# A new order of operations in all five queues of a cross-attention stage, with its stacked rows packed

**Profiler page.** One profiled execution on the slowest core, in us unless ns is written; L12 is line 12 of the kernel. 1 busy time (PEld: TensorE's weight loads), 2 busy tenths in 40 slices (PEclk: granted clock), 3 DMA queues, 4 the chain that ended last, 5 costly groups with the idle time before them and its releaser, 6 DMA issues. The chain is left out here.

```text
span 1357.3 us, 24150 instructions
## 1 busy us (share of the span) xinstructions
PE 1170.1 (86%) x7888; PEld 982.7 (72%) x7888; DVE 937.8 (69%) x2148; ACT 471.1 (35%) x1139; POOL 195.5 (14%) x178
## 2 busy tenths in 40 slices
PE   3577777887776699999999999999937999999998
PEld 2466666676654678787878787878726788888887
DVE  5646666666753766666666666666649988898897
ACT  2234344343433323232323232323224344344343
POOL 4212322223221320000000000000035200000000
PEclk9778999888988899999999999999969999999999
DMA  6655666666551310101010101010248466756753
GB/s 128 116 94 123 118 106 134 116 131 114 116 111 53 125 38 10 49 21 37 20 37 21 37 22 36 22 36 22 92 169 286 166 226 227 232 193 224 222 188 116
DMA packets 148161, 147.12 MB, mean 108 GB/s; under 512 B 48364, under 2 KB 143232, under 8 KB 147072
## 3 DMA queue, kind: packets, MB, share of 16 engines
q1 hardware_dynamic: 148096, 146.27, 41.5%
HBM read 106.37 MB, written 15.65 MB: 90 GB/s over the span
## 5 line engine op out<-in xcount | busy, mean ns | idle before, releaser
L1357 PE MATMUL ps<-c_ow,c_wh 128*128 (+1 forms) x896 | 322.0, 403 | 35.8 <-DVE c_wl L1306 35.8
L1054 DVE SCALAR_TENSOR_TENSOR b_vacc<-ps,b_gate,b_vacc 112x128 f32<-112x128 f32 x896 | 246.4, 344 | 129.9 <-ACT b_vacc L955 82.2
L1358 PE MATMUL ps<-c_ow,c_wl 128*128 (+1 forms) x896 | 253.8, 283 | 0.0
L1357 PEld LDWEIGHTS ps<-c_ow,c_wh 128*128 128x128 f32 x896 | 171.4, 191 | 80.6 <-issue 37.9
L1135 PE MATMUL ps<-v_hi,b_x2v 128*112 128x512 f32 x640 | 210.9, 398 | 0.0
L524 DVE TENSOR_REDUCE a_nm<-ps 112x2 f32<-112x750 f32 x128 | 119.8, 936 | 131.3 <-PE ps L655 129.6
L1288 ACT CAST c_wh<-ps 128x512 fp32r<-128x512 f32 x224 | 130.9, 587 | 196.3 <-DVE ps L1312 163.1
L1312 DVE TENSOR_TENSOR ps<-c_cx,c_gb 128x512 f32<-128x512 f32 x224 | 171.0, 786 | 17.3 <-DMA c_gb<-gscr 17.1
L400 ACT ACTIVATE a_pf<-ps 125x448 f32<-125x448 f32 x192 | 101.8, 539 | 213.4 <-PE ps L682 213.0
L1358 PEld LDWEIGHTS ps<-c_ow,c_wl 128*128 128x128 f32 x896 | 172.4, 192 | 0.0
L1306 DVE TENSOR_TENSOR c_wl<-ps,c_wh 128x512 fp32r<-128x512 f32 x224 | 153.6, 688 | 24.0 <-ACT c_wh L1288 15.5
(11 more groups left out here) (154 smaller groups left out, 1736.1 us busy)
## 6 DMA issues: line engine op xcount, KB each, us to landing
c_gb<-gscr SPq DMA_DIRECT2D x56, 1024.0 KB, 5.0
a_kst<-a_kh SPq DMA_DIRECT2D x64, 188.0 KB
cscr<-b_cs SPq DMA_DIRECT2D x32, 224.0 KB, 2.5
c_stage<-in_ow SPq DMA_DIRECT2D x7, 1024.0 KB, 9.2
c_cx<-cscr SPq DMA_DIRECT2D x7, 1024.0 KB, 5.7
a_cst<-in_ctxT SPq DMA_DIRECT2D x16, 376.0 KB, 4.2
a_kst<-a_kl SPq DMA_DIRECT2D x32, 188.0 KB
v_lo_full<-in_vw SPq DMA_DIRECT2D x16, 320.0 KB, 3.6
```

What stands on the lines that cost most here:

```text
L1054: ins = v.scalar_tensor_tensor(out=vacc[:, h], in0=PS[0:S, u % 4, k * P:(k + 1) * P], scalar=gate[:, G * odd + h, e:e + 1], in1=vacc[:, h] ...
L1357: mm(PS[:, 4 + 2 * slot + i], wh[q][:, e, r], ow[:, he], start=(first and e == 0), stop=False, skip_group_check=True)
L1358: m = mm(PS[:, 4 + 2 * slot + i, 0:D], wl[q][:, e, r], ow[:, he, 0], start=False, stop=False, skip_group_check=True)
```

**Starting point.**

| | us |
|---|---|
| median of 3 runs | 1360.74 (1359.55 to 1361.03) |
| the profiled execution | 1359.2 |
| its span | 1357.3 |
| TensorE matmuls busy | 1170.1 (86%) |
| TensorE weight loads busy | 982.7 (72%) |
| VectorE busy | 937.8 (69%) |
| ScalarE busy | 471.1 (35%) |
| GpSimd busy | 195.5 (14%) |

**Reference program.**

```python
def _L0_xcond_ref(query, key, value, tau, delta, Wq, bq, Wk, bk, Wv, bv, Wo, bo):   # H = 16 heads, DK = 16
    q = _split_heads(query @ Wq.T + bq)
    k = _split_heads(key @ Wk.T + bk)
    v = _split_heads(value @ Wv.T + bv)
    scores = jnp.einsum('bhqd,bhkd->bhqk', q, k)
    scores = scores * tau[:, :, None, None] + delta[:, None, None, :]
    scores = scores / jnp.sqrt(jnp.asarray(DK, scores.dtype))
    p_attn = jax.nn.softmax(scores, axis=-1)
    x = jnp.einsum('bhqk,bhkd->bhqd', p_attn, v)
    x = x.transpose(0, 2, 1, 3).reshape(query.shape[0], -1, H * DK)
    return x @ Wo.T + bo

# x is (16, 112, 256), ctx_1024 is (16, 375, 256)
x = x + _L0_xcond_ref(_layernorm(x, axis=-1), ctx_1024, ctx_1024, condB_tau[:, None], fside_BxS2_0, ...)
x = x + _L0_ffn_ref(_layernorm(x, axis=-1), ...)
```

**Change tried.**

1. The 50 rows of the second head half follow directly on the 50 of the first (they began at row 64 before), so `scores` contracts over 100 rows, not 114, and `scores_t` over 104, not all 128. `kst` is no longer cleared, and of `qst` only 104 rows are.
2. The step lists of all five engines have a new order. The first scores of batch b+2 stand at the end of step b (before: in the middle of the next step's unit 1). Key stacks and query stack alternate in SyncE's list, the doubling copy of the maxima is an operation of its own, and GpSimd's list runs over the steps from -2 on.
3. In the prologue x is loaded first, the norm and the split of `wk` come ahead of delta's, the biases `bv` and `bo` have a semaphore of their own, and VectorE's clearing is shorter.

The diff, with the old step lists (printed above) left out:

```diff
-ROW_M = 64 + ROW_D + 2
-ROWS_S = ROW_M
+HALF_ROWS = ROW_D + 2
+ROW_M = 2 * HALF_ROWS
+ROWS_T = ROW_M + 4
...
+        def on(b, work, *args):
+            if has(b):
+                work(b, *args)
...
             def stack_k(b, half):
...
-                else:
-                    sp.wait_ge(s[f"zeros{b}"], 2)
-                    if half == 0:
-                        fixed_rows(b)
+                elif half == 0:
+                    fixed_rows(b)
                 slot = kst[b % 3]
                 for j, part in enumerate((kh, kl, kh)):
-                    r = 64 * half + DK * j
+                    r = HALF_ROWS * half + DK * j
...
             def fixed_rows(b):
 
+                sp.wait_ge(s[f"zeros{b}"], 1)
...
             def step(b):                       # SyncE
...
+                on(b + 3, load_x)
+                on(b + 2, load_values)
+                on(b - 1, load_residual)
+                on(b, maxima, 1)
+                on(b - 2, store_x2)
+                on(b + 3, load_ctx)
+                on(b + 2, stack_k, 0)
+                on(b + 2, stack_q)
+                on(b + 2, stack_k, 1)
                 if b == B - 2:
                     sp.wait_ge(s["st_sc"], UN * b)
                     for i in range(N_QKW):
                         sp.dma_start(*qk_piece(t, dr, i)).then_inc(t["qkw_in"][i], 16)
...
+                on(b + 1, maxima, 0)
+                on(b - 1, store_x1)
+
+            load_x(0)
             load_ctx(0)
...
             def clear(i):                      # GpSimd
-                g.memset(kst[i][:].bitcast(F32), 0.0).then_inc(s[f"zeros{i}"], 1)
-                g.memset(qst[i][:].bitcast(F32), 0.0).then_inc(s[f"zeros{i}"], 1)
+                g.memset(qst[i][0:ROWS_T].bitcast(F32), 0.0).then_inc(s[f"zeros{i}"], 1)
...
+            for b in range(-2, B + 1):
+                on(b, v_split)
+                on(b + 2, c_low)
+                on(b + 2, q_low)
+                on(b - 1, residual)
+                on(b + 3, inverse_root)
+                on(b - 1, inverse_root2)
...
             def step(b):                       # ScalarE
...
+                on(b, softmax, 0)
+                on(b, softmax, 1)
+                on(b + 2, x_copy)
+                on(b - 1, weighted_copy)
+                on(b, softmax, 2)
+                on(b + 2, q_high)
+                on(b, max_high, 1)
+                on(b, softmax, 3)
+                on(b + 2, k_high, 0)
+                on(b - 1, attention_copy)
+                on(b, softmax, 4)
+                on(b, softmax, 5)
+                on(b + 2, k_high, 1)
+                on(b, softmax, 6)
+                on(b, softmax, 7)
+                on(b + 1, max_high, 0)
+                on(b, softmax, 8)
+                on(b, softmax, 9)
+                on(b - 1, x2_high)
+                on(b, softmax, 10)
+                on(b, softmax, 11)
+                on(b + 3, c_high)
...
-                if g % QUAD == QUAD - 1:
-                    if b:
-                        dve.wait_ge(s["mT"], 2 * (b - 1) + n + 1)
-                    dve.wait_ge(s["mx"], 8 * b + g + 1)
-                    v.tensor_copy(nmd[:, n], spread(nm[:, n], 2, 2)).then_inc(s["mxd"], 1)
+
+            def maxima_twice(b, n):
+                if b:
+                    dve.wait_ge(s["mT"], 2 * (b - 1) + n + 1)
+                dve.wait_ge(s["mx"], 8 * b + 4 * n + 4)
+                v.tensor_copy(nmd[:, n], spread(nm[:, n], 2, 2)).then_inc(s["mxd"], 1)
 
             def step(b):                       # VectorE
...
+                on(b + 1, maximum, 0)
+                on(b + 3, stats)
+                on(b + 1, values, 1)
+                on(b + 1, maximum, 1)
+                on(b + 2, q_scaled)
+                on(b - 1, attended)
+                on(b + 1, maximum, 2)
+                on(b, max_low, 1)
+                on(b + 2, k_low, 0)
+                on(b + 1, maximum, 3)
+                on(b + 1, maximum, 4)
+                on(b + 2, k_low, 1)
+                on(b + 3, norm)
+                on(b + 1, maxima_twice, 0)
+                on(b + 1, maximum, 5)
+                on(b - 1, residual_sum)
+                on(b + 1, max_low, 0)
+                on(b + 1, maximum, 6)
+                on(b - 1, x2_norm)
+                on(b + 2, values, 0)
+                on(b + 1, maximum, 7)
+                on(b - 1, x2_low)
+                on(b + 1, maxima_twice, 1)
...
             def scores(b, g):
...
-                    m = mm(PS[0:S, half, 0:SKP], qst[b % 3][0:ROWS_S, g, S * half:S * half + S], kst[b % 3][0:ROWS_S, g],
+                    m = mm(PS[0:S, half, 0:SKP], qst[b % 3][0:ROW_M, g, S * half:S * half + S], kst[b % 3][0:ROW_M, g],
...
             def step(b):                       # TensorE
...
+                on(b, scores_t, 0)
+                on(b + 2, x_transpose)
+                on(b, scores_t, 1)
+                on(b - 1, weighted, 1)
+                on(b + 1, scores, 1)
+                on(b + 2, q_project)
+                on(b - 1, weighted_transpose)
+                on(b + 1, scores, 2)
+                on(b, scores_t, 2)
+                on(b, max_transpose, 1)
+                on(b, scores_t, 3)
+                on(b + 2, k_project, 0)
+                on(b - 1, attention_transpose)
+                on(b, scores_t, 4)
+                on(b + 1, scores, 3)
+                on(b, scores_t, 5)
+                on(b + 2, k_project, 1)
+                on(b + 1, scores, 4)
+                on(b - 1, output_project)
+                on(b, scores_t, 6)
+                on(b, scores_t, 7)
+                on(b + 1, scores, 5)
+                on(b, weighted, 0)
+                on(b + 1, max_transpose, 0)
+                on(b, scores_t, 8)
+                on(b + 1, scores, 6)
+                on(b + 2, v_project, 0)
+                on(b + 2, v_project, 1)
+                on(b, scores_t, 9)
+                on(b, scores_t, 10)
+                on(b + 1, scores, 7)
+                on(b - 1, x2_transpose)
+                on(b, scores_t, 11)
+                on(b + 2, v_project, 2)
+                on(b + 2, scores, 0)
```

More of the change, by code:

```diff
@@ L35 @@
 RING = 8
-S_AT = (1, 2, 4, 5, 7, 8, 10, 11)
 EPS = 1e-5
@@ L139, in cross_block @@
         s = {n: ctx.enter_context(nc.semaphore("a_" + n)) for n in (
-            "wk_in", "wq_in", "wv_in", "wo_in", "small_in", "w_hi", "w_lo", "d_q", "d_hi", "d_lo", "d_out", "tau", "consts", "keep", "zeros0", "zeros1", "zeros2", "v_ones", "fixed", "blank",
+            "wk_in", "wq_in", "wv_in", "wo_in", "small_in", "bias_in", "w_hi", "w_lo", "d_q", "d_hi", "d_lo", "d_out", "tau", "consts", "keep", "zeros0", "zeros1", "zeros2", "v_ones", "fixed", "blank",
             "vst_in", "v_hi", "v_lo",
@@ L178, in stack_k @@
                     sp.wait_ge(s["st_sc"], UN * (b - 2))
-                else:
-                    sp.wait_ge(s[f"zeros{b}"], 2)
-                    if half == 0:
-                        fixed_rows(b)
+                elif half == 0:
+                    fixed_rows(b)
                 slot = kst[b % 3]
                 for j, part in enumerate((kh, kl, kh)):
-                    r = 64 * half + DK * j
+                    r = HALF_ROWS * half + DK * j
                     sp.dma_start(slot[r:r + DK].bitcast(F32), part[:, half].bitcast(F32)).then_inc(s[f"k_in{half}"], 16)
-                r = 64 * half + ROW_D
+                r = HALF_ROWS * half + ROW_D
                 sp.dma_start(slot[r:r + 2].bitcast(F32), spread(dscr[0:2, b, :], 1, HALF)).then_inc(s[f"k_in{half}"], 16)
             def fixed_rows(b):
+                sp.wait_ge(s[f"zeros{b}"], 1)
                 sp.dma_start(kst[b][ROW_M:ROW_M + 4].bitcast(F32), spread(dscr[2:6, 0, :], 1, HALF)).then_inc(s["fixed"], 16)
                 for half in range(2):
-                    r = 64 * half + ROW_D
+                    r = HALF_ROWS * half + ROW_D
                     sp.dma_start(qst[b][r:r + 2, :, S * half:S * half + S].bitcast(F32), spread(dscr[2:4, 0, 0:S], 1, HALF)).then_inc(s["fixed"], 16)
@@ L243, in step @@
                         sp.dma_start(*qk_piece(t, dr, i)).then_inc(t["qkw_in"][i], 16)
[L244 to L249, removed]
+                on(b + 1, maxima, 0)
+                on(b - 1, store_x1)
+            load_x(0)
             load_ctx(0)
             sp.dma_start(flat(w_full["wk"]), dr["wk"]).then_inc(s["wk_in"], 16)
-            load_x(0)
-            for o, a in ((d_in, dr["delta"]), (bk[:], dr["bk"]), (bq[:], dr["bq"]), (tau4[:], spread(dr["tau"], 0, 128)),
-                         (bv[:], spread(dr["bv"], 0, 128)), (bo[:], spread(dr["bo"], 0, 128))):
+            for o, a in ((d_in, dr["delta"]), (bk[:], dr["bk"]), (bq[:], dr["bq"]), (tau4[:], spread(dr["tau"], 0, 128))):
                 sp.dma_start(o, a).then_inc(s["small_in"], 16)
-            for n in ("wq", "wv", "wo"):
+            for n in ("wq", "wv"):
                 sp.dma_start(flat(w_full[n]), dr[n]).then_inc(s[n + "_in"], 16)
```

(89 more changed lines are left out.)

**Estimate beforehand.** TensorE, the fullest engine, sets the step by work plus waits: 3.2 plus 0.6 less 0.5 us, net 3.3 a step over 15 steps, gives 50 us; with about 4 us before the first scores, 1307 us, range 1278 to 1342.

**After the run.** Run time went up by 3.5%.

The changed kernel takes 1407.01 us (median of 4 runs, 1404.81 to 1411.67) against 1360.14 us before (4 runs): 1.035 times as long, 95% interval 1.0319 to 1.038. The profiled execution took 1405.31 us, its span is 1403.3 us.

What follows compares the result with a forecast made beforehand.

Steps and rivals of the forecast that it cites:

- the waits that were to go: First stage, TensorE: nearly all of the 2.2 us maxima wait and half the 2.0 us VectorE wait go, 3.2 us a step.
- The forecast of half of VectorE's wait: First stage: half of TensorE's 2.0 us a step waiting for VectorE to free the score banks was to go.
- they arrive near 19 to 20 us ... and I charge 0.5 us a step: End of a step: next batch's first scores need key halves and queries, arriving at 19 to 20 us; cost 0.5 us.
- The other side, as named: First stage: stacks arrive 5 us later, every step stops at its end, 24 us in all, about 1366 us; slower, chance 0.11.
- the clock was to rise: First stage, TensorE: fewer gaps should hold the granted clock higher, 0.6 us more a step, an estimate.
- the packing was to change nothing in a step: First stage matmuls: packing itself changes no column count and removes only the clearing of the key stacks.
- 4 us from the prologue: Before the first scores: the earlier norm and weight split should save about 4 us of the 35 us.

**Why the prediction was wrong.**

**Main cause.** The new order puts the first key projection behind the fourth unit of a step instead of behind the first, and so issues the key and query stacks 11.0 us after one batch's first scores (2.0 us before) and needs them for the next batch's first scores; from the first issue to the last landing 16.0 us pass, of which TensorE's own work covers 7.9 (in the kernel before 21.6 us lay there, and after the first batch nothing waited for the stacks). TensorE stops 8.3 us a batch, 132.1 us in 16 stops, and a step takes 26.2 us rather than 23.6 (the span of the scores over 16). With only the two key projections (and their copies and first stack) moved earlier in the step the kernel took 1356.08 us instead of 1407.01, and the stops fell to 18.2 us. With the new order and the old row places it took 1410.27 us, with the same stops: the packing is not needed for the loss.

**Right: the waits that were to go went.** The wait for the second half's maxima, 27.1 us in a steady stretch of 295 us, and that of the scores for VectorE, 25.3 us, are not in the changed kernel's list of waits in that stretch. Part of this may be the stop's doing, during which VectorE and the transfers catch up: with the key projections moved earlier, so that the stops were nearly gone, the scores waited 40.7 us for VectorE over the run (78.4 in the kernel before) and the units 38.1 us for the maxima (46.9; there they are issued behind a key stack). The forecast of half of VectorE's wait fits that kernel.

**Wrong: "they arrive near 19 to 20 us ... and I charge 0.5 us a step".** This is the step that failed. The stacks were to arrive at 19 us (first key half ready at 8 us of the step, 8.6 us to issue, 2.5 us to land); they arrived 27.0 us after the first scores, and the stop charged at 0.5 us a step was 8.3. All three terms were too small.

The first key half was taken to be ready 8 us into the step, from no row; its stack was issued 11.0 us after the first scores. TensorE starts each step at 1.2 GHz after the stop (clock 0.57 over 5 us; the weighted sum took 2.44 us there and 1.34 us later in the step): 5 us at 0.57 are 2.9 us of work at full clock, so some 2 of the 11.0 us follow from the stop itself, an estimate. SyncE's list, with the maxima, a store and the context load ahead of the stack, adds 1.1 us after the key half was ready.

The issues were taken as 8.6 us; they took 10.3 us (236.13 to 246.40), since one took 1.7 us instead of 0.6, and a pair 1.7 instead of 1.2. Why is open: the DMA engines were full then, but with a quarter of the key columns a pair took 2.0 us at a DMA share of 0.31.

The landing was taken as 2.5 us after the last issue, again from no row; it was 5.7 us, and the kernel before already took 4.6 us to land one 56 KB part of the queries. When only a quarter of the key columns was moved, with as many DMAs, the landing came 2.3 us after the last issue and the kernel took 1346.6 us: 2.5 us is about a landing at that kernel's DMA share of 0.31, and here the share is 0.98 to 1.19 from 236 to 248 us and 0.79 to 252. The mean share, 0.64 before, hid that, because in the new order the DMA engines stand nearly idle for 10 us of a step and the rest of it is a burst.

In these 16.0 us the DMA engines moved 228, 132, 137 and 179 GB/s in four stretches of 4 us, some 2.7 MB; one batch's stacks are 1,511 KB of it, and the context ahead of them and the store and loads behind them are most of the rest. What these other transfers cost the stacks was not tried. By the Trainium skill ("DMA: Bandwidth & Descriptors", section "Anatomy of one DMA — SWDGE (gpsimd) path") the moving part of a DMA, fitted there for transfers that GpSimd issues, is its bytes at 436 GB/s; for the 1,511 KB of one batch's stacks that would be about 3.5 us, an estimate. This trace does not agree for such a burst: the DMA engines moved 132 to 137 GB/s when their share was above 1. The measurement decides.

**The other side, as named.** The way to a loss was told in the prediction: stacks that arrive 5 us later, every step stopped at its end, 1366 us (which fits a step of 24 us). The mechanism is the one that came; the arrival was 7 to 8 us later (27.0 us after the first scores, not 19 to 20), and I gave it too little chance, 0.11. What should have warned: in the kernel before, 21.6 us lay between the first key stack's issue and the scores that need it, and I compared the arrival with a step's length, not with TensorE's work between these two points, 7.9 us in the new list.

**Wrong: the clock was to rise.** Fewer gaps were to hold it higher and save 0.6 us a step, a term worked out from no row, and no run shows it. It fell, from 0.91 to 0.82 in the stretch from 90 to 385 us: many short waits became one long one; the clock is 0.50 in the last 4 us of it and 0.57 in the 5 us behind it.

**Wrong in part: the packing was to change nothing in a step.** Put alone into the kernel before it took 1374.94 us against 1362.06, ratio 1.0099, with the granted clock at 0.86 instead of 0.91 in that stretch and the same waits. In the new order it made no difference to a step (26.2 and 26.3 us). Why the clock differs in the one order is open.

**Wrong: 4 us from the prologue.** The first scores came at 36.7 us rather than 35.2. The norm was ready earlier (it began at 10.07 us, before at 13.96), but here too the first scores waited 9.68 us for the stacks (2.08 before).

**A gain that was not there either.** Letting the first scores wait until the next step gave 1410.07 us, since the first unit then waits for maxima that were issued behind the stacks. Such maxima, 3.5 KB each, ended stops of 8.5 us on average between 90 and 385 us; issued ahead of the last key stack they ended stops of 3.4 us. By the Trainium skill ("DMA: Bandwidth & Descriptors", section "Queues, rings and completion order") each DMA engine takes its descriptors in ring order; these stops agree with that. Even so the kernel with the maxima ahead took 1408.46 us: the way from the first scores to the next key stack's issue (10.25 us) and the transfers (16.5 us) stayed as long.

**What to carry to other kernels.**

When in-order queues are reordered, follow each transfer round the loop: from its consumer to the producer of the next one, through the issue queue, the transfer with the DMA engines as full as they will then be, and back. A step can't be shorter than the longest such loop (over the number of steps that it spans), however well the waits elsewhere are filled. Place the producer of a large transfer as early in the step as its inputs allow, and its consumer as late; a mean DMA share of 0.6 says nothing of whether there is room at the place where the burst will fall.

**What the runs showed of the hardware.**

- An issue of one key or query part by SyncE's queue took 0.60 us for the most part, and a pair 1.19 to 1.24 us. Some took longer: 1.68 us, and a pair 1.71 us, at a DMA share above 1, but also a pair 2.01 us at a share of 0.31. What makes them longer is open.
- A DMA of 56 KB landed in 5.5 us in the burst of full key stacks, in 4.6 us in the kernel before (mean DMA share 0.64), and in 2.3 us when only a quarter of the key columns was moved (0.31).
- Packing the contraction rows (114 to 100 and 128 to 104) did not make a matmul shorter: the median of the scores is 335 ns before and 337 ns after, the shortest 327 ns in both. In the old order it came with a lower granted clock, 0.86 against 0.91.
